# Splitting the softplus of a selective-scan layer into halves, and moving one more product per 32 states to GpSimd

## The chip, the cores and the metric

The kernel runs on one core of a Trainium2 chip. The metric is the device time of one execution, in microseconds (us). Three executions of the kernel before took 36,845.08, 36,864.03 and 36,884.56 us; the median is 36,864.03 us. The last of the three is the one that was profiled.

## The reference

Sixteen images of 64 x 64 pixels and 128 channels (fp32) go through four layers, each added to its input after a group norm. All four layers run for one image before the next one starts. Only layer 2 is touched here: four directional state-space scans (rows, columns, and both reversed), over 256 inner channels with 16 states each. Per direction:

```python
# u: (256 channels, 4096 steps), dt_raw: 8-rank projection of u
delta = jax.nn.softplus(dt_raw @ dt_w.T + dt_b)
dA    = exp(delta[..., None] * A)                  # 16 states per channel
h     = dA * h + (delta * u)[..., None] * b[:, None, :]
y     = sum over the 16 states of h * c
```

Softplus is computed as relu(v) + ln(1 + exp(-|v|)). Where exp(-|v|) is small, a short series takes the place of the logarithm.

## The kernel before, in words

**Layout.** 128 channels lie on the partitions; the 256 inner channels are two halves, h = 0 and 1, side by side. A direction's 4096 steps are cut into 8 chunks of 512. So an image has 4 x 8 = 32 chunks (index g), and a chunk has 16 states (index n): 512 units (u = 16 g + n), each with a 128x1024 tile. Over 16 images that is 8192 units in 256 pairs of chunks.

**A unit.** GpSimd (POOL in the rows) makes the drive, Q = du x B, at L601. ScalarE (ACT) writes exp(delta A) for both halves into PSUM (`decays`, two 128x512 activations). VectorE (DVE) runs the recurrence over 1024 columns (L1772, a tensor_tensor_scan). The result is multiplied by C: by DVE at L1779, or for the units named in `POOL_STATES` by POOL at L612 (`weigh`). TensorE (PE) adds the products up in PSUM by a matmul with the identity, two per unit. There is a ring of seven Q buffers. Each engine's program is a fixed list in program order; `scan2` writes it for each engine.

**What orders POOL.** At step u its list is: the product du = delta x u of the next chunk if n is 12 (L591); the drive of unit u+3; then, for a unit in `POOL_STATES`, its weigh. The weigh of u waits until the scan of u is done and ACT has read the last column of the state (`carry`, 128x2).

**What orders ACT.** At step u: the decays of u+1, a part of the next chunk's softplus if one is due, the `seam` of u+2 (it adds the state carried from the chunk before into one column of Q, so it waits for the drive of u+2), and the carry of u.

**The softplus of the next chunk** runs beside the scan of this one: ACT takes six steps, at n = 15, 0, 3, 5, 6 and 8, DVE one 128x1024 operation (`log_small2`, L1755) after unit 6, PE three matmuls per half (`sum_dt2`) before unit 9, and ACT copies the sum at n = 10 and 11. Layer 3 does the same for one half-size tile in another form (L1845 to L1848: a scalar_tensor_tensor, a one-column memset, a copy_predicated).

**The stretch ahead of the scan** (in `block2`) computes the convolution: PE the first 128 channels, 72 matmuls, and DVE the others, nine operations for each of eight row groups. The softplus of chunk 0 lies within it.

Of the kernel before, what the change touches and what calls it, by code (L numbers as in the profile page):

```python
# [68 lines left out]
def program(nc, x_in, consts, d, out):  # L69
# [6 lines left out]
    with ctx:  # L76
# [1075 lines left out]
        def _(e):  # L1152
# [140 lines left out]
            def softplus2(g, part):  # L1293


                at = 10 * g
                bias = [DTB2[:, 2 * (g // NCH) + h:2 * (g // NCH) + h + 1] for h in range(2)]
                if part == 0:
                    for h in range(2):
                        e.wait_ge(S2.dt_raw, 2 * g + h + 1)  # L1300
                        act(S2.TA[:, ch(h)], bank(7 - h), ACT.Abs, bias=bias[h]).then_inc(S2.softplus, 1)
                elif part == 1:
# [3 lines left out]
                    for h in range(2):  # L1306
                        act(S2.DT[g % 2][:, ch(h)], bank(7 - h), ACT.Relu, bias=bias[h]).then_inc(S2.softplus, 1)
                elif part == 2:
                    if g:
                        e.wait_ge(S2.dt_summed, 2 * g)  # L1310
                    e.wait_ge(S2.softplus, at + 2)
                    act(S2.LE, S2.TA, ACT.Exp, scale=-1.0).then_inc(S2.softplus, 1)
                    e.wait_ge(S2.softplus, at + 5)
                    act(S2.TA, S2.TA, ACT.Relu, bias=LIM[:, 3:4]).then_inc(S2.softplus, 1)
                elif part == 3:
                    e.wait_ge(S2.softplus, at + 6)
                    act(S2.MK, S2.TA, ACT.Exp, bias=LIM[:, 3:4], scale=-1.0).then_inc(S2.softplus, 1)
                    e.wait_ge(S2.softplus, at + 7)
                    act(S2.raw(), S2.both(S2.MK), ACT.Square, bias=vec["series"],
                        scale=3 ** -0.5).then_inc(S2.softplus, 1)  # L1320
                elif part == 4:
                    act(S2.LE, S2.LE, ACT.Relu, bias=LIM[:, 2:3]).then_inc(S2.softplus, 1)
                else:
                    e.wait_ge(S2.softplus, at + 9)
                    act(S2.LE, S2.LE, ACT.Ln, bias=vec["one"], scale=128 / 129).then_inc(S2.softplus, 1)
# [668 lines left out]
```

## Time and profile before

| | |
|---|---|
| median of three executions | 36,864.03 us |
| profiled execution, its own time | 36,884.56 us |
| its span, first to last instruction | 36,882.7 us |
| outside the span | 1.86 us |
| busy: PE / DVE / ACT / POOL | 31,182.5 / 31,959.7 / 24,679.3 / 28,596.0 us |
| mean granted TensorE clock | 0.921 of full speed |

"Busy" is time in which an engine executes; waits and semaphore work are not in it. Sixteen images take about 2305 us each. In rows of the timeline the first number is the start in us from the beginning of the span, the second the duration; where the next instruction of the same engine starts before start plus duration, the two overlap, so the pace of an engine is read from start to start.

### The profile page before, as it was taken

How to read it: one execution, taken by the hardware profiler on the slowest of the kernel's cores; microseconds unless marked ns; L12 is line 12 of the kernel's file. 1: busy time of each engine (PE TensorE's matmuls, PEld its weight loads, DVE VectorE, ACT ScalarE, POOL GpSimd, SP SyncE). 2: the span in 40 equal slices, each digit the busy share in tenths (PEclk: the TensorE clock that was granted, in tenths of full speed). 3: DMA queues.
4: the chain of work that ended last, by engine and by line, in shares of the span. 5: the costliest groups of instructions: out<-in, count | busy, mean ns of one | idle time of the engine just before them, and what ended most of it. 6: DMA issues, size and time to landing. Idle time of an engine off the chain costs nothing. (4 is left out here: it accounts for less than half of the span.)

```text
span 36882.7 us, 298078 instructions
## 1 busy us (share of the span) xinstructions
PE 31182.5 (85%) x69732; PEld 12933.9 (35%) x69732; DVE 31959.7 (87%) x22739; ACT 24679.3 (67%) x46805; POOL 28596.0 (78%) x13244
## 2 busy tenths in 40 slices
PE   8888888888888888888888888888888888888888
PEld 3333333333333333333333333333333333333333
DVE  8969889698896988969889798896988969889698
ACT  6757667576675766757667576675766757667576
POOL 6949869498694986949869497694976949769497
PEclk9999999999999999999999999999999999999999
DMA  3424434244342443424434244342433424434244
GB/s 118 164 96 163 143 115 164 95 164 143 117 164 96 164 143 116 163 95 164 143 116 164 97 164 142 117 164 95 164 140 119 164 95 164 141 119 163 96 164 140
DMA packets 1387462, 5030.81 MB, mean 136 GB/s; under 512 B 164272, under 2 KB 165816, under 8 KB 1381440
## 3 DMA queue, kind: packets, MB, share of 16 engines
q1 hardware_dynamic: 1385536, 5010.20, 39.1%
q8 instruction: 590, 9.67, 0.1%
q14 instruction: 1336, 10.94, 0.1%
HBM read 4938.25 MB, written 71.30 MB: 136 GB/s over the span
## 5 line engine op out<-in xcount | busy, mean ns | idle before, releaser
L712 PE MATMUL PS<-WORK,CST 128*128 128x512 f32 x37568 | 18564.5, 641 | 3435.7 <-POOL WORK L612 1542.5
L601 POOL TENSOR_TENSOR WORK<-WORK,XN 128x1024 f32<-128x1024 f32 x7024 | 16408.1, 2363 | 252.3 <-ACT BIG L1157 252.3
L712 PEld LDWEIGHTS PS<-WORK,CST 128*128 128x128 f32 x37568 | 7456.4, 204 | 14479.7 <-issue 11148.6
L1157 ACT ACTIVATE PS<-WORK,AN 128x512 f32<-128x512 f32 x17408 | 11314.4, 680 | 936.3 <-DVE WORK L1779 200.4
L1772 DVE TENSOR_TENSOR_SCAN PS<-PS,HST,WORK 128x1024 f32<-128x1024 f32 x4224 | 9905.0, 2345 | 171.8 <-ACT PS L1157 160.8
L1772 DVE TENSOR_TENSOR_SCAN WORK<-PS,HST,WORK 128x1024 f32<-128x1024 f32 x1920 | 4497.6, 2343 | 30.8 <-ACT PS L1157 30.8
L1157 ACT ACTIVATE WORK<-HST,WORK,AT 128x1 f32<-128x1 f32 x6144 | 2329.4, 379 | 1864.6 <-POOL WORK L601 1824.6
L1779 DVE TENSOR_TENSOR WORK<-PS,WORK 128x1024 f32<-128x1024 f32 x2624 | 3214.0, 1225 | 90.5
L682 POOL MEMSET XN<- 128x66 f32 x32 | 4.9, 153 | 4018.5 <-DVE SM L1650 3833.9
L612 POOL TENSOR_TENSOR WORK<-WORK,CWIDE 128x1024 f32<-128x1024 f32 x1296 | 3063.0, 2363 | 13.3 <-DVE WORK L1772 13.3
L712 PE MATMUL PS<-QLAST,CST 128*128 128x512 f32 x4672 | 2523.5, 667 | 580.7 <-POOL QLAST L612 307.7
L1779 DVE TENSOR_TENSOR WORK<-PS,CWIDE 128x1024 f32<-128x1024 f32 x2208 | 2704.7, 1225 | 76.2
L601 POOL TENSOR_TENSOR QLAST<-WORK,XN 128x1024 f32<-128x1024 f32 x1168 | 2760.4, 2363 | 0.0
L1157 ACT ACTIVATE WORK<-PS 128x512 f32<-128x512 f32 (+2 forms) x2240 | 1308.0, 598 | 1658.7 <-PE PS L712 1116.1
L1157 ACT ACTIVATE HST<-PS 128x2 f32<-128x2 f32 x5600 | 912.2, 163 | 2202.5 <-DVE WORK L1779 1451.2
L612 POOL TENSOR_TENSOR WORK<-WORK 128x1024 f32<-128x1024 f32 x896 | 2116.2, 2362 | 346.4 <-issue 176.9
L591 POOL TENSOR_TENSOR WORK<-WORK,BIG 128x1024 f32<-128x1024 f32 x512 | 1337.7, 2613 | 998.1 <-ACT WORK L1157 998.1
L712 PE MATMUL PS<-XN,TAP 128*128 128x512 f32 x4608 | 2074.9, 603 | 34.6 <-DVE XN L1666 34.6
L651 POOL TENSOR_TENSOR WORK<-WORK 128x512 f32<-128x512 f32 x1024 | 1275.1, 1268 | 839.6 <-DMA WORK<-xbc_rows 771.8
L712 PE MATMUL PS<-BIG,XP 128*40 128x512 f32 x2304 | 1571.3, 805 | 281.3 <-ACT BIG L1157 281.3
L1157 ACT ACTIVATE WORK<-WORK,LIM 128x1024 f32<-128x1024 f32 x1536 | 1749.0, 1139 | 17.2
L1157 ACT ACTIVATE WORK<-PS,DTB 128x512 f32<-128x512 f32 x2304 | 1448.9, 672 | 417.9 <-PE PS L712 417.7
(186 smaller groups left out, 34655.9 us busy)
## 6 DMA issues: line engine op xcount, KB each, us to landing
XN<-xbc_rows SPq DMA_DIRECT2D x4096, 512.0 KB, 3.7
WORK<-xbc_rows SPq DMA_DIRECT2D x2816, 512.0 KB, 4.4
CWIDE<-xbc_rows SPq DMA_DIRECT2D x2304, 512.0 KB, 3.8
BIG<-in_spec_dram SPq DMA_DIRECT2D x32, 2048.0 KB, 12.0
X<-in_x_dram SPq DMA_DIRECT2D x68, 512.0 KB, 4.2
xbc_rows<-L0S SPq DMA_DIRECT2D x512, 64.0 KB, 3.4
out_dram<-X SPq DMA_DIRECT2D x64, 512.0 KB, 4.0
xbc_rows<-WORK SPq DMA_DIRECT2D x128, 32.0 KB, 1.6
```

The lines of the kernel that those rows point to most:

```text
L591: nc.gpsimd.tensor_tensor(S.like(S.DU[g % 2], g), S.like(S.DT[g % 2], g), S.cols(BIG1, g), MUL).then_inc(S.du_ready, 1)
L601: nc.gpsimd.tensor_tensor(S.both(S.Q[u % 7]), S.both(S.DU[u // SN % 2]), S.wide(S.BW, u).unsqueeze(1).to_broadcast([P, 2, NT]), MUL).then_ ...
L612: nc.gpsimd.tensor_tensor(q, q, S.wide(S.CW, u).unsqueeze(1).to_broadcast([P, 2, NT]), MUL).then_inc(S.weighed_pool, 1)
L651: nc.gpsimd.tensor_tensor(S.Q[u % 6], S.DU[u // SN3 % 2], S.wide(S.BW, u), MUL).then_inc(S.drive, 1)
L682: nc.gpsimd.memset(XN3[:, 0, :], 0.0).then_inc(frame_zero, 1)
L712: return nc.tensor.matmul(o, w, r, start=start, stop=stop)
L1157: return nc.scalar.activation(o, i, f, **k)
L1772: V.tensor_tensor_scan(o, a, b, HST2[:, first:first + 1] if c else 0.0, MUL, ADD).then_inc(S.scanned, 1)
L1779: V.tensor_tensor(S.both(S.Q[u % 7]), PS[:, lo:lo + 2, :], S.wide(S.CW, u).unsqueeze(1).to_broadcast([P, 2, NT]), MUL).then_inc(S.weighed_ ...
```

## The change

- `POOL_STATES` goes from ten to eleven units of every 32. It was 1, 4, 7, 10, 13 in both chunks of a pair; now it is 1, 4, 7, 9, 11, 13 in the even chunk and 1, 4, 7, 10, 13 (17, 20, 23, 26, 29) in the odd one.
- The softplus is computed by halves. For each half ACT runs six 128x512 activations (Abs, Exp, Relu, a mask by Relu, Square, Ln). The series result replaces the logarithm by a predicated copy on DVE, as in layer 3, and no longer by a clamped sum; so PE adds two tiles per half and not three.
- ACT's second Exp of a half waits for DVE's steps on the half before it, since E is one half-size buffer. DVE's steps come after unit 4 (half 0) and unit 9 (half 1), PE's sums before units 6 and 9, ACT's copies at n = 9 and 11. The row projection, the step projection and the copy of the rows move one unit earlier.
- Two constants and their tile columns go, and the small row tile R moves to another place in SBUF.

```diff
-POOL_STATES = (1, 4, 7, 10, 13, 17, 20, 23, 26, 29)
+POOL_STATES = (1, 4, 7, 9, 11, 13, 17, 20, 23, 26, 29)
...
-                s.LE, s.TA, s.MK = (take(w) for _ in range(3))
-                s.R = L0S[:, 0:NT]
+                s.LE = take(w)
+                s.TA, s.E, s.MK, s.R = (take(NT) for _ in range(4))
...
             def sum_dt2(g, h):
 
-                e.wait_ge(S2.softplus, 10 * (g + 1))
-                e.wait_ge(S2.dt_steps, g + 1)
+                e.wait_ge(S2.softplus, 12 * g + 6 * h + 6)
+                e.wait_ge(S2.dt_steps, 4 * g + 2 * h + 2)
                 mm(bank(7 - h), EYE, S2.DT[g % 2][:, ch(h)], True, False)
-                mm(bank(7 - h), EYE, S2.MK[:, ch(h)], False, False)
                 mm(bank(7 - h), EYE, S2.LE[:, ch(h)], False, True).then_inc(S2.dt_summed, 1)
...
+            def softplus2(g, h, part):
+
+                at = 12 * g + 6 * h
+                raw = bank(7 - h)
+                bias = DTB2[:, 2 * (g // NCH) + h:2 * (g // NCH) + h + 1]
                 if part == 0:
+                    e.wait_ge(S2.dt_raw, 2 * g + h + 1)
+                    act(S2.TA, raw, ACT.Abs, bias=bias).then_inc(S2.softplus, 1)
+                    if 2 * g + h:
+                        e.wait_ge(S2.dt_steps, 2 * (2 * g + h))
+                    e.wait_ge(S2.softplus, at + 1)
+                    act(S2.E, S2.TA, ACT.Exp, scale=-1.0).then_inc(S2.softplus, 1)
                 elif part == 1:
...
+                    act(S2.DT[g % 2][:, ch(h)], raw, ACT.Relu, bias=bias).then_inc(S2.softplus, 1)
+                    e.wait_ge(S2.softplus, at + 2)
+                    act(S2.MK, S2.E, ACT.Relu, bias=vec["edge"], scale=-1.0).then_inc(S2.softplus, 1)
+                else:
+                    e.wait_ge(S2.softplus, at + 3)
+                    act(raw, S2.E, ACT.Square, bias=vec["series"], scale=3 ** -0.5).then_inc(S2.softplus, 1)
                     if g:
+                        e.wait_ge(S2.dt_summed, 2 * g + h - 1)
+                    act(S2.LE[:, ch(h)], S2.E, ACT.Ln, bias=vec["one"]).then_inc(S2.softplus, 1)
...
+                        if n in (0, 3):
+                            softplus2(g + 1, 0, 1 + n // 3)
+                        if n in (5, 6, 8):
+                            softplus2(g + 1, 1, (n - 4) // 2)
+                        if n in (9, 11):
+                            copy_dt2(g + 1, (n - 9) // 2)
...
-            def log_small2(g):
-
-                e.wait_ge(S2.softplus, 10 * g + 8)
-                V.scalar_tensor_tensor(S2.both(S2.MK), S2.raw(), 13.0 / 16, S2.both(S2.MK), ADD, MUL).then_inc(S2.dt_steps, 1)
+            def log_small2(g, h):
+
+                raw = bank(7 - h)
+                e.wait_ge(S2.softplus, 12 * g + 6 * h + 6)
+                V.scalar_tensor_tensor(raw, raw, 13.0 / 16, S2.E, ADD, MUL).then_inc(S2.dt_steps, 1)
+                e.wait_ge(S2.dt_steps, 4 * g + 2 * h + 1)
+                V.memset(SM[:, 12:13], 0.0)
+                V.copy_predicated(S2.LE[:, ch(h)], S2.MK.bitcast(mybir.dt.uint32), raw).then_inc(S2.dt_steps, 1)
...
-                        if n == 6:
-                            log_small2(g + 1)
+                        if n == 4:
+                            log_small2(g + 1, 0)
+                        if n == 9:
+                            log_small2(g + 1, 1)
```

**GpSimd's list in an even chunk**, before: from the weigh of unit 7 to the weigh of unit 13. L601 is a drive, L612 a weigh, L591 the du product; XN holds B, CWIDE or WORK the C rows, QLAST is the seventh Q buffer.

```order
L612 TENSOR_TENSOR WORK<-WORK,CWIDE 128x1024
L601 TENSOR_TENSOR WORK<-WORK,XN 128x1024 x3
L612 TENSOR_TENSOR WORK<-WORK 128x1024
L601 TENSOR_TENSOR WORK<-WORK,XN 128x1024
L591 TENSOR_TENSOR WORK<-WORK,BIG1 128x1024
L601 TENSOR_TENSOR WORK<-WORK,XN 128x1024
L601 TENSOR_TENSOR QLAST<-WORK,XN 128x1024
L612 TENSOR_TENSOR WORK<-WORK,CWIDE 128x1024
```

The same stretch in the changed kernel, from the weigh of unit 7 to that of unit 13 (drives are L594, weighs L605, du L584 there):

```order
L605 TENSOR_TENSOR WORK<-WORK,CWIDE 128x1024
L594 TENSOR_TENSOR WORK<-WORK,XN 128x1024 x2
L605 TENSOR_TENSOR QLAST<-QLAST,WORK 128x1024
L594 TENSOR_TENSOR WORK<-WORK,XN 128x1024 x2
L605 TENSOR_TENSOR WORK<-WORK 128x1024
L584 TENSOR_TENSOR WORK<-WORK,BIG1 128x1024
L594 TENSOR_TENSOR WORK<-WORK,XN 128x1024
L594 TENSOR_TENSOR QLAST<-WORK,XN 128x1024
L605 TENSOR_TENSOR WORK<-WORK,CWIDE 128x1024
```

Between the two outer weighs stood one weigh (of unit 10), and now there are two (of units 9 and 11).

**DVE's list in the same chunk**, before: from the weigh of unit 5 to the scan of unit 10, with the softplus step (L1755) after unit 6. A scan stands as SCALAR_TENSOR_TENSOR at L1772; a scan with no L1779 behind it is weighed by GpSimd.

```order
L1779 TENSOR_TENSOR WORK<-PS,CWIDE 128x1024
L1772 SCALAR_TENSOR_TENSOR PS<-PS,HST2,WORK 128x1024
L1779 TENSOR_TENSOR WORK<-PS,CWIDE 128x1024
L1755 SCALAR_TENSOR_TENSOR WORK<-PS,WORK 128x1024
L1772 SCALAR_TENSOR_TENSOR WORK<-PS,HST2,WORK 128x1024
L1772 SCALAR_TENSOR_TENSOR PS<-PS,HST2,WORK 128x1024
L1779 TENSOR_TENSOR WORK<-PS,WORK 128x1024
L1772 SCALAR_TENSOR_TENSOR PS<-PS,HST2,QLAST 128x1024
L1779 TENSOR_TENSOR QLAST<-PS,WORK 128x1024
L1772 SCALAR_TENSOR_TENSOR WORK<-PS,HST2,WORK 128x1024
```

In the changed kernel, from the end of half 0's steps (after unit 4) to those of half 1 (after unit 9); scans are L1764, weighs L1771:

```order
L1747 COPY_PREDICATED WORK<-WORK,PS 128x512
L1764 SCALAR_TENSOR_TENSOR PS<-PS,HST2,WORK 128x1024
L1771 TENSOR_TENSOR WORK<-PS,CWIDE 128x1024
L1764 SCALAR_TENSOR_TENSOR PS<-PS,HST2,WORK 128x1024
L1771 TENSOR_TENSOR WORK<-PS,CWIDE 128x1024
L1764 SCALAR_TENSOR_TENSOR WORK<-PS,HST2,WORK 128x1024
L1764 SCALAR_TENSOR_TENSOR PS<-PS,HST2,WORK 128x1024
L1771 TENSOR_TENSOR WORK<-PS,WORK 128x1024
L1764 SCALAR_TENSOR_TENSOR QLAST<-PS,HST2,QLAST 128x1024
L1744 SCALAR_TENSOR_TENSOR PS<-PS,WORK 128x512
L1746 MEMSET SM 128x1
L1747 COPY_PREDICATED WORK<-WORK,PS 128x512
```

Unit 9 has lost its weigh on DVE, and one 128x1024 step has become twice three small ones.

## Rows read from the trace of the kernel before

**Rows 1.** Busy time in the scan of the third image: PE, PEld, DVE, ACT, POOL; clock, DMA.
```profile
4990.00:6590.00 1600.00, 1371.86 (x2721) 528.76 (x2720) 1572.03 (x868) 1204.83 (x2362) 1582.92 (x681) 0.93 0.47 163
```

**Rows 2.** Waits of DVE, then of POOL, in that stretch: total, times, longest.
```profile
DVE PS L1772 <- ACT PS L1157: 12.5, 29, 0.8
...
POOL WORK L612 <- issue: 10.5, 20, 0.8
POOL WORK L612 <- DVE PS L1772: 4.4, 3, 2.2
```

**Rows 3.** Timeline of DVE in the scan: start, duration, line, operation.
```profile
5979.19 2.35 DVE L1772 TENSOR_TENSOR_SCAN PS<-PS,HST,WORK 128x1024 f32<-128x1024 f32 x1
...
5982.72 2.35 DVE L1772 TENSOR_TENSOR_SCAN PS<-PS,HST,WORK 128x1024 f32<-128x1024 f32 x1
...
5988.80 2.36 DVE L1772 TENSOR_TENSOR_SCAN PS<-PS,HST,WORK 128x1024 f32<-128x1024 f32 x1 [0.22 <-ACT PS L1157]
...
5995.86 2.35 DVE L1772 TENSOR_TENSOR_SCAN WORK<-PS,HST,WORK 128x1024 f32<-128x1024 f32 x1
5998.12 2.34 DVE L1772 TENSOR_TENSOR_SCAN PS<-PS,HST,WORK 128x1024 f32<-128x1024 f32 x1
...
6005.16 1.21 DVE L1755 SCALAR_TENSOR_TENSOR WORK<-PS,WORK 128x1024 f32<-128x1024 f32 x1
6006.29 2.34 DVE L1772 TENSOR_TENSOR_SCAN WORK<-PS,HST,WORK 128x1024 f32<-128x1024 f32 x1
...
6107.96 1.22 DVE L1755 SCALAR_TENSOR_TENSOR WORK<-PS,WORK 128x1024 f32<-128x1024 f32 x1
```

**Rows 4.** Timeline of POOL in the scan.
```profile
6019.12 2.36 POOL L612 TENSOR_TENSOR WORK<-WORK 128x1024 f32<-128x1024 f32 x1 [0.52 <-issue]
6021.44 2.35 POOL L601 TENSOR_TENSOR WORK<-WORK,XN 128x1024 f32<-128x1024 f32 x1
6023.75 2.35 POOL L591 TENSOR_TENSOR WORK<-WORK,BIG 128x1024 f32<-128x1024 f32 x1
```

**Rows 5.** The du product over the whole run: count | busy, mean ns | idle before.
```profile
L591 POOL TENSOR_TENSOR WORK<-WORK,BIG 128x1024 f32<-128x1024 f32 x512 | 1337.7, 2613 | 998.1 <-ACT WORK L1157 998.1
```

**Rows 6.** Timeline of layer 3: its softplus steps on DVE, and POOL beside them.
```profile
6740.38 0.67 DVE L1845 SCALAR_TENSOR_TENSOR PS<-PS,WORK 128x512 f32<-128x512 f32 x1
6741.10 1.28 POOL L659 TENSOR_TENSOR WORK<-WORK,CWIDE 128x512 f32<-128x512 f32 x1
6741.10 0.73 DVE L1848 COPY_PREDICATED WORK<-WORK,PS 128x512 f32<-128x512 uint32 x1
6741.12 0.06 DVE L1847 MEMSET SM<- 128x1 f32 x1
6741.72 1.22 DVE L1863 TENSOR_TENSOR_SCAN PS<-PS,WORK 128x512 f32<-128x512 f32 x1
```

**Rows 7.** All predicated copies of the run: ns min/median/max, first and last start.
```profile
L1848 DVE COPY_PREDICATED WORK<-WORK,PS x128: 720/732/747, 2104.2 to 36833.3; 128x512 f32<-128x512 uint32 x128
```

**Rows 8.** Timeline of ACT around one unit: seam, then two decays.
```profile
6018.52 0.38 ACT L1157 ACTIVATE WORK<-HST,WORK,AT 128x1 f32<-128x1 f32 x1
...
6018.80 0.19 ACT L1157 ACTIVATE HST<-WORK 128x2 f32<-128x2 f32 x1
6018.89 1.29 ACT L1157 ACTIVATE PS<-WORK,AN 128x512 f32<-128x512 f32 x2
```

**Rows 9.** Timeline ahead of the scan: softplus of chunk 0, PE's sum, the first scan.
```profile
4898.65 2.42 ACT L1157 ACTIVATE WORK<-PS,DTB 128x512 f32<-128x512 f32 x4
...
4905.56 1.23 DVE L1755 SCALAR_TENSOR_TENSOR WORK<-PS,WORK 128x1024 f32<-128x1024 f32 x1 [5.79 <-ACT PS L1157]
...
4907.79 1.28 ACT L1157 ACT_TABLE_LOAD   x1
...
4914.01 5.31 PE L712 MATMUL PS<-WORK,CST 128*128 128x512 f32 x12
...
4950.31 2.30 DVE L1772 TENSOR_TENSOR_SCAN PS<-PS,WORK 128x1024 f32<-128x1024 f32 x1 [18.25 <-ACT PS L1157]
```

More of the change, by code:

```diff
@@ L6 @@
-import math
 import numpy as np
@@ L930, in scan2 @@
                     if g + 1 < KDIR * NCH:
+                        if n == 6:
+                            sum_dt2(g + 1, 0)
                         if n == 9:
-                            for h in range(2):
-                                sum_dt2(g + 1, h)
+                            sum_dt2(g + 1, 1)
                     else:
@@ L936, in scan2 @@
                     if g + 2 < KDIR * NCH:
-                        if n == 11:
+                        if n == 10:
                             for h in range(2):
                                 rows2(g + 2, h)
-                        if n == 13:
+                        if n == 12:
                             for h in range(2):
@@ L1291, in split2 @@
                 act(S2.R[0:40, :], bank(7)[0:40, :], ACT.Copy).then_inc(S2.rows_copied, 1)
-            def softplus2(g, part):
-                at = 10 * g
-                bias = [DTB2[:, 2 * (g // NCH) + h:2 * (g // NCH) + h + 1] for h in range(2)]
+            def softplus2(g, h, part):
+                at = 12 * g + 6 * h
+                raw = bank(7 - h)
+                bias = DTB2[:, 2 * (g // NCH) + h:2 * (g // NCH) + h + 1]
                 if part == 0:
-                    for h in range(2):
-                        e.wait_ge(S2.dt_raw, 2 * g + h + 1)
-                        act(S2.TA[:, ch(h)], bank(7 - h), ACT.Abs, bias=bias[h]).then_inc(S2.softplus, 1)
+                    e.wait_ge(S2.dt_raw, 2 * g + h + 1)
[4 more added lines that the diff above has]
+                    act(S2.E, S2.TA, ACT.Exp, scale=-1.0).then_inc(S2.softplus, 1)
                 elif part == 1:
@@ L1305, in softplus2 @@
                         e.wait_ge(S2.du_ready, g - 1)
-                    for h in range(2):
-                        act(S2.DT[g % 2][:, ch(h)], bank(7 - h), ACT.Relu, bias=bias[h]).then_inc(S2.softplus, 1)
-                elif part == 2:
-                    if g:
[L1310 to L1325, printed above, removed]
+                    act(S2.DT[g % 2][:, ch(h)], raw, ACT.Relu, bias=bias).then_inc(S2.softplus, 1)
[4 more added lines that the diff above has]
+                    act(raw, S2.E, ACT.Square, bias=vec["series"], scale=3 ** -0.5).then_inc(S2.softplus, 1)
+                    if g:
+                        e.wait_ge(S2.dt_summed, 2 * g + h - 1)
+                    act(S2.LE[:, ch(h)], S2.E, ACT.Ln, bias=vec["one"]).then_inc(S2.softplus, 1)
             def copy_dt2(g, h):
@@ L1407, in scan2 @@
                 decays(0)
-                softplus2(1, 0)
+                softplus2(1, 0, 0)
                 for u in range(S.units):
@@ L1424, in scan2 @@
                     if g + 2 < KDIR * NCH:
-                        if n == 13:
+                        if n == 12:
                             split2(g + 2)
                         if n == 15:
-                            softplus2(g + 2, 0)
+                            softplus2(g + 2, 0, 0)
                     if u + 2 < S.units and S.of(u + 2)[1]:
@@ L1456, in block2 @@
                         exp_and_log()
-                        for part in range(6):
-                            softplus2(0, part)
+                        for h in range(2):
+                            for part in range(3):
+                                softplus2(0, h, part)
                     if j == 4:
@@ L1610, in _ @@
             e.wait_ge(weights_in, NLOADS)
-            e.wait_ge(lim_set, 4)
+            e.wait_ge(lim_set, 2)
             for t in (AN2, AN3):
@@ L1808, in block2 @@
                     if j == 4:
-                        log_small2(0)
+                        log_small2(0, 0)
+                        log_small2(0, 1)
                 scan2()
```

10 lines of the change are left out of this document (1 added, 9 removed).

## The prediction, as it was put on record

> **What bounds the kernel now.** I read the busy shares first: DVE 87% and POOL 78% of the whole span, no engine full. Then the stages. In the third image's scan POOL is busy 1582.9 us of 1600 and DVE 1572.0, while PE has 1371.9 and ACT 1204.8 [rows 1]. The low share of the whole is an average over stages in which POOL rests; in the scan both POOL and DVE are full. The waits say the same: in those 1600 us DVE waits for ACT's decays in 29 places, 12.5 us in all, and POOL before its weighs for 10.5 + 4.4 us [rows 2]. So each of the two has about 1% of slack.
>
> The timeline gives each engine's pace, start to start. DVE: a unit that it weighs itself takes 5982.72 − 5979.19 = 3.53 us, one that POOL weighs 5998.12 − 5995.86 = 2.26, the softplus step 6006.29 − 6005.16 = 1.13 [rows 3]. POOL: each 128x1024 product 2.31 us (2.32 for the weigh, 2.31 for the drive) [rows 4]; the du product has two durations, 2.61 on average, so 2.57 start to start once the 0.04 of overlap of its neighbours is taken off [rows 4, 5].
>
> A pair of chunks (32 units) asks of DVE 22 × 3.53 + 10 × 2.26 + 2 × 1.13 = 102.5 us, and of POOL 42 × 2.31 + 2 × 2.57 = 102.2. Two softplus steps that stand a pair apart start at 6005.16 and 6107.96: 102.80 us [rows 3]. The two loads are equal to 0.3%, and the period is hardly above them. Whatever adds work to both makes the scan longer; what adds to one alone also does.
>
> **The change, part by part.**
>
> *One weigh from DVE to POOL, in 256 pairs.* DVE gives back 3.53 − 2.26 = 1.27 us each, −325 us. POOL takes one product more, 2.31 us each, +591 us. Nothing hides it: POOL's 1% of waits comes from its weighs waiting for scans.
>
> *The softplus by halves, on DVE.* Layer 3 has exactly these operations at this size. From the start of the scalar_tensor_tensor to the next scan: 6741.72 − 6740.38 = 1.34 us, with the memset beside the copy [rows 6]. Two halves, 2.68, in place of 1.13 is +1.55 us a chunk. Of an image's 32 chunks 31 lie in the scan, 496 in all: +769 us. With the weigh, DVE's list grows by 769 − 325 = +444 us.
>
> *On ACT.* Four half-size and six full-size activations a chunk become twelve half-size. A half-size one is 2.42 / 4 = 0.6 us [rows 9], so ACT's work falls. ACT is not full (75%), so I cost this at nothing. Its cover is the scan of the unit before; if an ACT step comes late, the decays behind it in its list are late and DVE waits for them, as it does now for 0.22 us [rows 3]. Between ends, from the waits: if all of that went, 12.5 us an image, −200 us; if each chunk had one more late half-size step of 0.7 us, +347 us. I take 0. The new wait of ACT at n = 5 (Exp for DVE's steps after unit 4) has the decays of unit 6 and the Abs ahead of it, 1.29 + 0.6 us [rows 8, 9], against 1.34 for the steps; so it is over when ACT comes to it. What is queued behind it is the seam of unit 7 and the decays of unit 7.
>
> *On PE.* Two of six matmuls of `sum_dt2` go: 5.31 / 3 = 1.77 us a chunk [rows 9]. In the scan PE has 14% to spare, so that is worth nothing. Ahead of the scan it is worth all of it: PE runs the convolution there without a gap up to ACT's last activation, and the first scan waits for that, 18.25 us [rows 9]. 16 × 1.77 = −28 us. There ACT's twelve steps take 12 × 0.6 = 7.3 us plus one handover to DVE and back, and had 4907.79 − 4898.65 = 9.1 before; DVE's own steps fall where it waited 5.79 us. PE asks for the result at 4914.01, 6 us later. So that stretch loses nothing. R's new place and the moved projections only change what already has slack of a unit.
>
> *The order of the two lists.* This is the part that totals don't show. In the even chunk POOL now has the weighs of 7, 9 and 11, then du and the drive of 15. The weigh of 7 can't start before DVE's scan of 7 ends. From there POOL has nine products up to the end of drive 15, 8 × 2.31 + 2.57 = 21.05 us. The carry stands ahead of it, 0.25, and a drive has the seam, a carry and the decays behind it on ACT before the scan can start, 0.38 + 0.19 + 1.29 = 1.9 us [rows 8]. Together 23.2 us. DVE, from the end of scan 7 to the start of scan 15, has 4 × 3.53 + 3 × 2.26 + 1.34 = 22.2. So it waits 1.0 us. Before, the same link was 7 × 2.31 + 2.57 + 0.25 + 1.9 = 20.9 against 5 × 3.53 + 2 × 2.26 = 22.2, and was open by 1.3. From scan 15 round to the end of scan 7 of the next pair DVE goes on at full pace. The period by this chain is DVE's whole list, 102.5 + 4 × 1.34 − 2 × 1.13 − 1.27 = 104.3, plus 1.0, plus the stall of 0.22 in both chunks [rows 3]: 105.8, against 102.80: +3.0 us a pair. One chunk in eight has no seam and no carry, where POOL's own +2.31 stands. 256 × (7/8 × 3.0 + 1/8 × 2.31) = +746 us.
>
> **The sum.** POOL alone: 591 − 28 = +563. The chain: 746 − 28 = +718. The chain supposes that every link is met exactly in every pair; the rows beside POOL's pace are sure. I take +640 us, half way. On the profiled execution that is 36,884.6 + 640 = 37,525; its time is 20.5 us above the median of the three runs, so the forecast is 36,864 + 640 = **37,500 us**, 1.7% slower. Its own range is +500 to +800.
>
> The Trainium skill has a rule that speaks against this change (SBUF — State Buffer, "Who interferes with whom"): a VectorE instruction with two SBUF inputs and a GpSimd instruction that reads SBUF exclude each other for a whole instruction. Where the predicated copy's target counted as its second input, it would be one. This case's trace disagrees so far: the copy beside a POOL product takes 0.73 us, and POOL 1.28 [rows 6], and all 128 copies lie between 720 and 747 ns [rows 7].
>
> **The rivals.**
>
> 1. *DVE sets the pace and its waits go.* POOL's lead swallows its added weigh, and ACT's smaller steps clear the stall: 444 − 200 − 28 = +216, 37,080; with the stalls kept +416, 37,280. For it: today's period is nearer DVE's sum. Against: POOL's list has no 2.31 us of slack a pair, only 1% of 103, 1.0. 12%.
>
> 2. *ACT's late steps.* Twelve steps that each wait for the one before, copies at n = 9 and 11 that wait for PE and DVE, take 0.7 us more in every chunk: +640 + 347 = 37,850. For it: DVE's only waits are for ACT. Against: ACT has 25% of rest. 18%.
>
> 3. *The copy and POOL hold one another.* Place: the two predicated copies of each chunk, 992 in the scan, each of which would find a POOL product running. At half a product, 1.15 us each, +1141 us on top: 38,640. It decides if the copy's duration shows it. Against it rows 6 and 7. 3%.
>
> 4. *The other side: PE sets the pace.* If it were the sums (PE 86% busy) that hold the Q ring and so the drives, then two matmuls fewer would shorten each chunk by 1.77 us: −878 − 28, 35,960, faster. The point from which it decides is where POOL's drives wait for PE's sums. Against: no such wait stands among POOL's rows, only weighs waiting [rows 2]. 3%.
>
> 5. *It all comes to nothing:* the leads absorb everything and rest was larger than I see, within 0.2%. 2%.
>
> **How the numbers follow.** The forecast holds 62%. About 0.2% (74 us) is what a measurement of this kernel can tell from no change. Slower by more: 62 + 12 + 18 + 3 = 95%; same 2%; faster 3%. For 8 in 10 the range takes in the forecast's own range and most of rivals 1 and 2: 37,250 to 37,820.
>
> **What would show it.** POOL's busy time in a scan stays near 99% of a stretch that is about 40 us longer an image. The time between the second steps of two chunks a pair apart is 105 to 106 us, not 102.8. Each half's steps on DVE take 1.34 us. DVE starts to wait for decays near units 15 to 17 of a pair, where ACT's seam has waited for a drive; if DVE's only waits stay at n = 2, the chain is wrong and POOL alone holds. The first scan of an image comes 1.8 us earlier after the start of its layer. The forecast is wrong if the pair's period is under 104 us (POOL can't then have had its 45 products of 2.31), or over 107 (a wait that I don't list), or if the predicated copy or POOL's products have longer durations than now.

## The result, and the profile after

The changed kernel took 37,443.87, 37,455.13, 37,465.07 and 37,474.51 us: median 37,460.1. The kernel before, four executions, had a median of 36,873.5. The ratio is 1.016, with a 95% interval of 1.0147 to 1.0172. So it is slower by 587 us. The profiled execution took 37,456.65 us, its span is 37,454.9.

First the page of the changed kernel, busy time of each engine:

```profile
PE 30637.5 (82%) x67684; PEld 12543.2 (33%) x67684; DVE 32390.7 (86%) x25043; ACT 23954.3 (64%) x47829; POOL 29180.5 (78%) x13498
```

DVE has 431.0 us more than before (31,959.7) and POOL 584.5 more (28,596.0). Predicted were +444 and +591. PE has 545 less and ACT 725 less. The work moved as counted; what remains is how it became time.

The same stretch of the third image's scan, the kernel before first and the changed one second (columns: wall time, then PE, PEld, DVE, ACT, POOL busy, clock, DMA share, GB/s):

```profile
5100.00:6500.00 1400.00, 1200.36 (x2378) 460.39 (x2378) 1374.39 (x758) 1055.85 (x2067) 1384.49 (x596) 0.93 0.47 164
```

```profile
5100.00:6500.00 1400.00, 1149.83 (x2227) 434.19 (x2226) 1365.11 (x861) 991.79 (x2068) 1380.93 (x595) 0.92 0.46 160
```

POOL is as full as before (98.6% against 98.9%), DVE a little less full (97.5% against 98.2%), and there is less PE work in the same wall time: the scan goes slower, and both full engines have got a little more rest. The waits of the changed kernel in this scan, 5100 to 6600 us (engine, tile, line, what it waited for: us in total, times, longest):

```profile
DVE PS L1764 <- ACT PS L1150: 20.5, 25, 1.5
DVE WORK L1764 <- ACT PS L1150: 2.9, 3, 1.0
DVE PS L1764 <- POOL WORK L594: 1.7, 5, 0.4
...
POOL WORK L605 <- DVE WORK L1764: 17.3, 19, 1.3
POOL QLAST L605 <- DVE QLAST L1764: 2.6, 2, 1.3
```

And DVE's waits in the kernel before, in the same 1500 us:

```profile
DVE PS L1772 <- ACT PS L1157: 12.3, 28, 0.8
DVE WORK L1772 <- ACT PS L1157: 2.2, 3, 0.9
DVE PS L1772 <- ACT HST L1157: 0.9, 1, 0.9
```

That is 15.4 us before, in waits of at most 0.9; now it is 25.1, and single waits reach 1.5. The timeline of DVE in one even chunk of the changed kernel (start, duration, line, operation; in brackets the idle time before it):

```profile
6099.83 0.67 DVE L1744 SCALAR_TENSOR_TENSOR PS<-PS,WORK 128x512 f32<-128x512 f32 x1
6100.55 0.74 DVE L1747 COPY_PREDICATED WORK<-WORK,PS 128x512 f32<-128x512 uint32 x1
6100.57 0.06 DVE L1746 MEMSET SM<- 128x1 f32 x1
6101.18 2.35 DVE L1764 TENSOR_TENSOR_SCAN PS<-PS,HST,WORK 128x1024 f32<-128x1024 f32 x1
...
6133.55 2.36 DVE L1764 TENSOR_TENSOR_SCAN PS<-PS,HST,QLAST 128x1024 f32<-128x1024 f32 x1 [0.82 <-ACT PS L1150]
...
6143.58 2.36 DVE L1764 TENSOR_TENSOR_SCAN PS<-PS,HST,WORK 128x1024 f32<-128x1024 f32 x1 [0.59 <-ACT PS L1150]
...
6205.57 0.67 DVE L1744 SCALAR_TENSOR_TENSOR PS<-PS,WORK 128x512 f32<-128x512 f32 x1
```

The half's steps take 6101.18 − 6099.83 = 1.35 us. The first of them stands 6205.57 − 6099.83 = 105.74 us after itself a pair later. And the scan at 6133.55, which is unit 15, waited 0.82 us. POOL's own timeline shows why (L594 drive, L605 weigh, L584 du):

```profile
6110.93 2.35 POOL L605 TENSOR_TENSOR WORK<-WORK,CWIDE 128x1024 f32<-128x1024 f32 x1 [0.42 <-DVE WORK L1764]
6113.24 4.67 POOL L594 TENSOR_TENSOR WORK<-WORK,XN 128x1024 f32<-128x1024 f32 x2
6117.87 2.35 POOL L605 TENSOR_TENSOR WORK<-WORK 128x1024 f32<-128x1024 f32 x1
6120.17 4.67 POOL L594 TENSOR_TENSOR WORK<-WORK,XN 128x1024 f32<-128x1024 f32 x2
6124.79 2.35 POOL L605 TENSOR_TENSOR WORK<-WORK 128x1024 f32<-128x1024 f32 x1
6127.10 2.35 POOL L584 TENSOR_TENSOR WORK<-WORK,BIG 128x1024 f32<-128x1024 f32 x1
6129.41 2.34 POOL L594 TENSOR_TENSOR QLAST<-WORK,XN 128x1024 f32<-128x1024 f32 x1
...
6174.63 2.36 POOL L605 TENSOR_TENSOR WORK<-WORK 128x1024 f32<-128x1024 f32 x1 [1.26 <-DVE WORK L1764]
```

The weigh of unit 7 waits for its scan (0.42). It is the first of nine products without a gap, up to the end of drive 15 at 6131.75. Behind it come ACT's seam, carry and decays:

```profile
6131.79 0.39 ACT L1150 ACTIVATE QLAST<-HST,QLAST,AT 128x1 f32<-128x1 f32 x1 [3.23 <-POOL QLAST L594]
6132.08 0.19 ACT L1150 ACTIVATE HST<-WORK 128x2 f32<-128x2 f32 x1
6132.17 1.28 ACT L1150 ACTIVATE PS<-WORK,AN 128x512 f32<-128x512 f32 x2
```

and the scan 1.8 us after the drive. The row at 6174.63 is the other side of the loop: POOL, ahead by then, waits 1.26 us for the scan of unit 26.

To see where the time went I averaged, over the 16 images of each profiled execution, the durations of the stages, and over 240 pairs (all but the first of each image; the period over the 224 of them that have a next one) the idle time of DVE ahead of each scan and of POOL ahead of each weigh, by unit. These averages are worked out from the two traces:

| per image, us | before | after | x 16 |
|---|---|---|---|
| group-norm sums of layer 2 to its first scan | 94.07 | 92.22 | −30 |
| first to last scan | 1648.44 | 1688.43 | +640 |
| rest of layer 2 behind the last scan | 83.08 | 81.61 | −24 |
| layer 3 (its code is unchanged) | 264.56 | 263.70 | −14 |
| layers 0 and 1 | 212.86 | 212.83 | 0 |

Together +572, and the two spans differ by 572.2.

| per pair, us | before | after |
|---|---|---|
| period | 103.46 | 105.97 |
| DVE idle | 1.04: unit 2 0.33, unit 18 0.36, others 0.35 | 1.78: unit 15 0.96, 16 0.11, 17 0.20, 18 0.50 |
| POOL idle | 1.08: unit 10 0.58, 26 0.50 | 1.28: unit 7 0.18, 26 1.07 |

The average of 0.96 at unit 15 hides different cases. In the two directions by rows the du product takes 2.35 us; POOL waits 0.43 for scan 7, and DVE then waits 0.84 at unit 15. In the two by columns du takes 2.87; POOL has no wait at weigh 7, which starts only 0.07 later behind the scan, and DVE waits 1.45. So the wait at unit 15 grows with a product in the link, as it should if the link makes it. In the first pair of a direction it is only 0 to 0.33; there DVE waits at 16 and 17 too. One pair by columns, DVE's scan 15 and then POOL from weigh 7:

```profile
5604.15 2.36 DVE L1764 TENSOR_TENSOR_SCAN PS<-PS,HST,WORK 128x1024 f32<-128x1024 f32 x1 [1.46 <-ACT PS L1150]
```

```profile
5580.95 2.38 POOL L605 TENSOR_TENSOR QLAST<-QLAST,CWIDE 128x1024 f32<-128x1024 f32 x1
...
5597.15 2.90 POOL L584 TENSOR_TENSOR WORK<-WORK,BIG 128x1024 f32<-128x1024 f32 x1
5599.98 2.38 POOL L594 TENSOR_TENSOR WORK<-WORK,XN 128x1024 f32<-128x1024 f32 x1
```

### The profile page after: what moved, and what is told of

The parts are those of the page before. It is cut to its first block and busy times, and to the rows that moved or that the text cites. A ratio compares the mean times of both kernels' runs of the same rounds, so it can differ in the third digit from the quotient of the medians.

```text
span 37454.9 us, 298300 instructions
## 1 busy us (share of the span) xinstructions
PE 30637.5 (82%) x67684; PEld 12543.2 (33%) x67684; DVE 32390.7 (86%) x25043; ACT 23954.3 (64%) x47829; POOL 29180.5 (78%) x13498
## 5 line engine op out<-in xcount | busy, mean ns | idle before, releaser
L705 PE MATMUL PS<-WORK,CST 128*128 128x512 f32 x35520 | 18064.6, 651 | 4497.2 <-POOL WORK L605 2574.4
L594 POOL TENSOR_TENSOR WORK<-WORK,XN 128x1024 f32<-128x1024 f32 x7024 | 16419.3, 2366 | 250.2 <-ACT BIG L1150 250.2
L705 PEld LDWEIGHTS PS<-WORK,CST 128*128 128x128 f32 x35520 | 7066.0, 207 | 15395.2 <-issue 11016.3
L1764 DVE TENSOR_TENSOR_SCAN PS<-PS,HST,WORK 128x1024 f32<-128x1024 f32 x4048 | 9492.4, 2345 | 335.8 <-ACT PS L1150 325.0
L1764 DVE TENSOR_TENSOR_SCAN WORK<-PS,HST,WORK 128x1024 f32<-128x1024 f32 x2096 | 4908.1, 2342 | 63.1 <-ACT PS L1150 62.5
L605 POOL TENSOR_TENSOR WORK<-WORK,CWIDE 128x1024 f32<-128x1024 f32 x1296 | 3062.7, 2363 | 65.5 <-DVE WORK L1764 59.3
L1771 DVE TENSOR_TENSOR WORK<-PS,WORK 128x1024 f32<-128x1024 f32 x2416 | 2959.4, 1225 | 83.3
L605 POOL TENSOR_TENSOR WORK<-WORK 128x1024 f32<-128x1024 f32 x1104 | 2607.6, 2362 | 343.5 <-DVE WORK L1764 343.5
L1771 DVE TENSOR_TENSOR WORK<-PS,CWIDE 128x1024 f32<-128x1024 f32 x2208 | 2704.6, 1225 | 76.1
L594 POOL TENSOR_TENSOR QLAST<-WORK,XN 128x1024 f32<-128x1024 f32 x1168 | 2763.7, 2366 | 0.0
L1150 ACT ACTIVATE WORK<-PS 128x512 f32<-128x512 f32 (+2 forms) x2752 | 1585.3, 588 | 1087.7 <-PE PS L705 542.4
L584 POOL TENSOR_TENSOR WORK<-WORK,BIG 128x1024 f32<-128x1024 f32 x512 | 1342.5, 2622 | 968.5 <-ACT WORK L1150 968.5
L1150 ACT ACTIVATE WORK<-PS,DTB 128x512 f32<-128x512 f32 x2304 | 1538.6, 668 | 397.7 <-PE PS L705 397.5
L1764 DVE TENSOR_TENSOR_SCAN PS<-PS,HST,QLAST 128x1024 f32<-128x1024 f32 x688 | 1613.1, 2345 | 46.6 <-ACT PS L1150 41.2
```

Source lines behind the costliest of these rows:

```text
L584: nc.gpsimd.tensor_tensor(S.like(S.DU[g % 2], g), S.like(S.DT[g % 2], g), S.cols(BIG1, g), MUL).then_inc(S.du_ready, 1)
L594: nc.gpsimd.tensor_tensor(S.both(S.Q[u % 7]), S.both(S.DU[u // SN % 2]), S.wide(S.BW, u).unsqueeze(1).to_broadcast([P, 2, NT]), MUL).then_ ...
L605: nc.gpsimd.tensor_tensor(q, q, S.wide(S.CW, u).unsqueeze(1).to_broadcast([P, 2, NT]), MUL).then_inc(S.weighed_pool, 1)
L705: return nc.tensor.matmul(o, w, r, start=start, stop=stop)
L1150: return nc.scalar.activation(o, i, f, **k)
L1764: V.tensor_tensor_scan(o, a, b, HST2[:, first:first + 1] if c else 0.0, MUL, ADD).then_inc(S.scanned, 1)
```

## The experiments

All pages and times are of one core, as above; each run was timed against the kernel before on the same chip. "Idle" and "period" are the averages just described.

### The halves with the old weighs

```diff
-POOL_STATES = (1, 4, 7, 9, 11, 13, 17, 20, 23, 26, 29)
+POOL_STATES = (1, 4, 7, 10, 13, 17, 20, 23, 26, 29)
```

> The changed kernel with the ten weighs of before: the softplus part alone. DVE's list of a pair is 22 x 3.53 + 10 x 2.26 + 4 x 1.34 = 105.6 us, POOL's is 102.2, as before. Theory 'lists and link' (DVE's and POOL's lists, and the link from POOL's weigh of unit 7 to the drive of 15): the link is open, DVE's list decides, +769 - 28 = +741 us, 37,600 us, which is slower than the changed kernel. Rival 'POOL's list alone sets the time': nothing but the 28 us ahead of the scan, 36,850. Rival 'ACT's late steps cause the loss': as slow as the changed kernel or a little less, 37,400 to 37,460, and DVE's waits for decays stay at 1.4 us a pair.

Median 37,235.2 us against 36,865.9: ratio 1.010 [1.0083, 1.0117], +369 us. The largest group of scans on the page of this run (count | busy, mean ns | idle before):

```profile
L1764 DVE TENSOR_TENSOR_SCAN PS<-PS,HST,WORK 128x1024 f32<-128x1024 f32 x4224 | 9901.3, 2344 | 3.7 <-ACT PS L1150 3.7
```

DVE has no rest (idle 0.03 us a pair), POOL has 2.80. DVE alone sets the pace; its list here is 102.5 + 4 × 1.34 − 2 × 1.13 = 105.6, on average 0.24 less (one chunk in eight, the first of a direction, has scans of 2.28 us in place of 2.34), and the period is 105.24. So the list was right. But the kernel before did not run at 102.80 a pair, it ran at 103.46, of which DVE stood idle for 1.04. That rest vanishes when DVE's list grows past POOL's. The list grows by 3.1, the time by 1.8. No theory had this, and all three missed: +741 counted the growth and forgot the rest that it eats, 1.04 × 256 = 266 us of the 372 that it is too high.

### Eleven weighs with the old softplus

```diff
-POOL_STATES = (1, 4, 7, 10, 13, 17, 20, 23, 26, 29)
+POOL_STATES = (1, 4, 7, 9, 11, 13, 17, 20, 23, 26, 29)
```

(on the kernel before)

> The kernel before with only the eleventh weigh (units 9 and 11 in place of 10): the weigh part alone. POOL's list is 104.5 us a pair, DVE's 102.5 - 1.27 = 101.2. 'Lists and link': the link is closed on DVE's side by 23.2 - 20.9 = 2.3 us, so 101.2 + 2.3 + 0.4 = 103.9 by the link and 104.5 by POOL's list; POOL decides, and the pair grows from the 103.2 measured to 104.5 or 104.9: +330 to +440 us, 37,200 to 37,310. 'DVE's list alone sets the time': -325 us, 36,550. 'POOL's added product counts in full over today's waits': +591, 37,460.

Median 37,325.3 us: 1.0126 [1.0109, 1.0143], +459. The scans on the page, then the timeline at unit 15 of one pair:

```profile
L1772 DVE TENSOR_TENSOR_SCAN PS<-PS,HST,WORK 128x1024 f32<-128x1024 f32 x4048 | 9492.5, 2345 | 714.6 <-ACT PS L1157 707.2
```

```profile
6112.26 2.36 DVE L1772 TENSOR_TENSOR_SCAN PS<-PS,HST,QLAST 128x1024 f32<-128x1024 f32 x1 [2.12 <-ACT PS L1157]
```

DVE is idle 4.02 us a pair, 2.02 of it at unit 15 and 0.60 at unit 12. The period is 105.35, and POOL, with a list of 104.5, idles 0.68 of it, nearly all at unit 26. So POOL's list does not quite decide alone, and the time lies a little above the 330 to 440 us that were expected. The link from weigh 7 to drive 15 closes here with 2 us and not 1, since DVE's list in between is shorter by 1.34 (no step of half 1 lies in it). This half of the change costs +459, the other +369; together they cost 587, not 828, for each raises the same shared pace.

### The changed kernel, weighs spread evenly

```diff
-POOL_STATES = (1, 4, 7, 9, 11, 13, 17, 20, 23, 26, 29)
+POOL_STATES = (1, 4, 7, 10, 13, 16, 19, 22, 25, 28, 31)
```

> The changed kernel with its eleven weighs spread evenly, units 1, 4, 7, ... 31. Both lists stay as in the changed kernel, 104.3 (DVE) and 104.5 us (POOL) a pair; only the link from the weigh of 7 to the drive of 15 changes: one weigh fewer on POOL in it, so it is open by about 1 us. 'Lists and link': the period falls from 105.7 to 104.7 or 104.9 us, -200 to -260 us against the changed kernel, 37,200 to 37,260, and the wait of DVE at unit 15 is gone. 'POOL's list alone': no change, 37,460.

Median 37,166.4 us: 1.0082 [1.0065, 1.0099], 294 us less than the changed kernel. That is a little more than was expected. The same work is done on each engine; only the places differ. The larger of two groups of DVE's waits in 1500 us, and POOL's only one:

```profile
DVE PS L1764 <- ACT PS L1150: 9.3, 11, 1.6
...
POOL WORK L605 <- issue: 0.9, 3, 0.4
```

The period is 104.70. POOL's list is 43 × 2.31 + 2 × 2.57 = 104.5 and it idles 0.44, of which all but 0.10 is one wait of 5.1 us at the last weigh of an image. No wait is left at unit 15; DVE waits 0.62 at unit 17. An image's scan is 18.15 us shorter (1688.43 − 1670.28), so of the +640 in the scan 290 is the price of the places. The other 350 stays where the weighs are spread: there POOL's longer list sets the pace. The run moves the weighs of the odd chunk as well, so it does not show that all of the 290 is the link; the wait at unit 15, which is gone, was 0.96 × 256 = 246 us. That link is the weighs of 7, 9 and 11 with du in one run of POOL's list.

### The PE matmuls put back

```diff
+                mm(bank(7 - h), EYE, S2.DT[g % 2][:, ch(h)], True, True)
```

(ahead of the first matmul of each half's sum, so that PE has three again; the next matmul starts the sum anew, so its product is dropped)

> The changed kernel with the first identity matmul of each half of the softplus sum made twice (the first one a finished sum of its own, which the second overwrites): PE does the six matmuls of before. Theory: worth 1.77 us ahead of each scan and nothing within it, +28 us against the changed kernel, 37,490. Rival 'PE's sums hold the ring of Q buffers': +1.77 us in each of 496 chunks more, +880 us, 38,340.

Median 37,448.7 us: 1.0165 [1.0149, 1.018]; the changed kernel's was 1.016. In the scan nothing changes: 1688.55 us an image against 1688.43. Ahead of it an image has 94.05 against 92.22, +1.83, where one matmul set of 1.77 us was expected. So both statements on PE stand: worth nothing in the scan, worth its whole length ahead of it. The 29 us of all images do not show in the total, because the rest of layer 2 behind the scan was 79.53 an image against 81.61. That stage has the same code in both; what moves it was not found.

### Relu of the softplus one unit later, in the kernel before

```diff
-                        if n in (0, 3, 5, 6, 8):
-                            softplus2(g + 1, 1 + (0, 3, 5, 6, 8).index(n))
+                        if n in (1, 3, 5, 6, 8):
+                            softplus2(g + 1, 1 + (1, 3, 5, 6, 8).index(n))
```

> The kernel before with ACT's two Relu activations of the softplus at n = 1 in place of n = 0. In its trace DVE waits 0.33 and 0.36 us a pair at n = 2 for the decays, which stand behind Abs (n = 15) and Relu (n = 0) on ACT. Theory 'DVE's list plus its waits': those waits go and nothing comes in their place, -0.7 x 256 = -180 us, 36,690. Rival 'POOL's list (102.2 us a pair) and its own waits (1.1 us) are as near, so DVE's wait only changes its place': between -50 us and no change, 36,820 to 36,870.

Median 36,840.2 us against 36,851.1, ratio 0.9997 [0.9988, 1.0006]: no difference. DVE's waits at units 2 and 18 (0.33 and 0.36) are gone, and stand at 5 and 21 (0.28 and 0.25) and elsewhere; idle 1.02 a pair against 1.04. The waits of DVE in the kernel before are not a cost of that step. Something else gives DVE this much rest, and the late step only says where it is taken. The second theory held.

### No softplus step on DVE

```diff
-                    act(S2.raw(), S2.both(S2.MK), ACT.Square, bias=vec["series"],
-                        scale=3 ** -0.5).then_inc(S2.softplus, 1)
+                    act(S2.TA, S2.MK, ACT.Square).then_inc(S2.softplus, 1)
...
-                e.wait_ge(S2.dt_steps, g + 1)
+                mm(bank(7 - h), NEGH[:, :], S2.TA[:, ch(h)], False, False)
...
-                        if n == 9:
+                        if n == 8:
```

(on the kernel before; `log_small2` is gone, NEGH is the identity times −0.5, and ACT's last part is due at n = 7)

> The kernel before with the series of the small values on PE: ACT squares the clamped value (SBUF to SBUF), PE adds it with a weight of -1/2 as a fourth tile of the sum (the third-order term of the series is left out, at most 1.6e-7), and DVE's step L1755 is gone. ACT's last step is at n = 7 and PE's sum before unit 8. POOL's list stays 102.2 us a pair, DVE's falls by 2 x 1.13 to 100.0. 'Two lists': POOL alone decides, from 103.2 to 102.3 or 102.7, -130 to -230 us, plus 28 us ahead of the scan for two more matmuls: 36,670 to 36,770. 'DVE's list alone': -578 + 28, 36,320. 'PE gets in the way' (eight matmuls for six, 6.9 us in one piece ahead of the sum of unit 8): slower than 36,870.

Median 36,630.4 us: 0.9941 [0.9926, 0.9957], −221 us, a little faster than 'two lists' had it. The third-order term of the series is left out, here and in the five runs below that have no step on DVE. The period is 102.69; POOL idles only 0.26 and its list is 102.2. DVE idles 2.44, of which 1.11 at unit 15 and 0.86 at unit 31: both are drives behind the du product. POOL sets the pace. The page, for comparison with the next runs:

```profile
L1768 DVE TENSOR_TENSOR_SCAN PS<-PS,HST,WORK 128x1024 f32<-128x1024 f32 x4224 | 9902.3, 2344 | 418.8 <-ACT PS L1158 410.4
```

### The same with nine weighs

```diff
-POOL_STATES = (1, 4, 7, 10, 13, 17, 20, 23, 26, 29)
+POOL_STATES = (1, 5, 8, 12, 15, 19, 22, 26, 29)
```

> As the run before, and POOL weighs nine units of 32 (1, 5, 8, 12, 15, 19, 22, 26, 29): POOL's list is 41 x 2.31 + 2 x 2.57 = 99.9 us, DVE's 23 x 3.52 + 9 x 2.26 = 101.3. 'Two lists': DVE decides, 101.3 to 101.8, against 103.2 now: -360 to -490 us, plus 28: 36,410 to 36,540, faster than both kernels. If the link or ACT or PE costs what it did before (1.0 us a pair of waits), 102.3: -230 + 28, 36,660.

Median 36,696.6 us: 0.996 [0.9945, 0.9976], 66 us more than with ten, and slower than both numbers expected. The period is 102.71 with POOL idle for 2.60 and DVE for 1.38 (0.73 at unit 16, 0.47 at 31). POOL's list is a product shorter and DVE's 1.27 longer, and the time stays: neither list decides, the links between them do. DVE's larger wait, at unit 16, is for the drive that stands behind du and the weigh of 12 on POOL.

### The kernel before, weighs placed around du

```diff
-POOL_STATES = (1, 4, 7, 10, 13, 17, 20, 23, 26, 29)
+POOL_STATES = (1, 4, 7, 9, 15, 17, 20, 23, 25, 31)
```

> The kernel before with its ten weighs moved so that the du product (n = 12 and 28) counts as one of them: units 1, 4, 7, 9, 15, 17, 20, 23, 25, 31. Both lists keep their sums, 102.2 us a pair. In the trace of before POOL waits 0.58 us at the weigh of 10 and 0.50 at 26, and DVE at 12 to 18 and at 2. Theory 'waits come from the bunch of a weigh, du and a weigh': POOL's work is even now, and the period falls from 103.4 to 102.5 or 102.8, -150 to -230 us, 36,620 to 36,700. Rival 'the waits come from ACT alone': no change within 50 us, 36,850. If the two weighs at 7 and 9, or 23 and 25, make a link of their own as in the changed kernel, +1 us a pair, 37,100.

Five rounds: 36,636.4 us against 36,857.8, ratio 0.9937 [0.9924, 0.9951], −221 us. Between units 9 and 15, where POOL has du, it has no weigh. The scans on its page:

```profile
L1772 DVE TENSOR_TENSOR_SCAN PS<-PS,HST,WORK 128x1024 f32<-128x1024 f32 x4224 | 9897.1, 2343 | 52.5 <-ACT PS L1157 52.2
```

And its largest waits in one scan, 5100 to 6550 us:

```profile
DVE PS L1772 <- ACT PS L1157: 6.9, 14, 1.6
...
POOL WORK L612 <- issue: 2.3, 6, 1.3
```

DVE idles 0.44 a pair and POOL 0.70 (0.25 without a wait of 6.9 us at the last weigh of an image), and the period is 102.59, where DVE's list is 102.5 and POOL's 102.2. So most of the 1% of slack of both came from the places of the weighs. My reading is that du beside the weighs of 10 and 13 made POOL late, DVE then waited, and later POOL waited for DVE; the run moves four weighs at once and does not tell them apart. With the same work and one line changed, 0.6% of the kernel's time goes.

### No step on DVE, weighs around du, ten and nine

```diff
+POOL_STATES = (1, 4, 7, 9, 15, 17, 20, 23, 25, 31)
...
+POOL_STATES = (1, 4, 7, 9, 15, 18, 22, 25, 31)
```

(two kernels, each the one without DVE's step with one of these lines)

> The kernel without DVE's step, with the same ten units: POOL's list 102.2, DVE's 100.0, measured 102.7 a pair with POOL's waits at 0.26 us. POOL is full already, so by 'two lists' nothing but those 0.26 us can go: -60 us at most, 36,570 to 36,630.

> The kernel without DVE's step and with nine weighs, now at 1, 4, 7, 9, 15, 18, 22, 25, 31. Lists 99.9 (POOL) and 101.3 (DVE); with the weighs at 5, 12 and others the pair took 102.7, POOL waiting 1.5 us at 5 and DVE 0.7 at 16. Theory 'bunches': 101.5 to 102.0, -180 to -310 us against that run, 36,390 to 36,520, the fastest of all. Rival 'the two engines wait for each other wherever the weighs stand': unchanged, 36,700.

Ten weighs: 36,825.9 us, 0.9991 [0.9981, 1.0], 195 us more than the same kernel with the old places. This expectation missed. Nine weighs: 36,549.6, 0.9914 [0.9899, 0.9929], −308 us, the fastest of the study, a little short of what was expected. (It leaves out the third-order term; the fastest kernel that computes everything is the one before this, 36,636.4.) The scans of the two, ten first:

```profile
L1768 DVE TENSOR_TENSOR_SCAN PS<-PS,HST,WORK 128x1024 f32<-128x1024 f32 x4224 | 9913.0, 2347 | 259.1 <-ACT PS L1158 232.3
L1768 DVE TENSOR_TENSOR_SCAN WORK<-PS,HST,WORK 128x1024 f32<-128x1024 f32 x1920 | 4497.6, 2343 | 231.2 <-ACT PS L1158 231.2
```

```profile
L1768 DVE TENSOR_TENSOR_SCAN PS<-PS,HST,WORK 128x1024 f32<-128x1024 f32 x4416 | 10352.6, 2344 | 71.5 <-ACT PS L1158 69.8
L1768 DVE TENSOR_TENSOR_SCAN WORK<-PS,HST,WORK 128x1024 f32<-128x1024 f32 x1728 | 4047.5, 2342 | 99.8 <-ACT PS L1158 99.8
```

With ten, DVE idles 2.97 a pair, most of it at units 15, 31, 12, 21 and 5, and in 1450 us of a scan ACT waits for PE, with the copies of the rows (L0S) and of the sums (most of WORK):

```profile
ACT L0S L1158 <- PE PS L713: 97.3, 27, 4.8
ACT WORK L1158 <- PE PS L713: 96.9, 99, 4.9
```

These waits do not tell the two apart: the kernel without DVE's step and with the old places, 195 us faster, has nearly as much of them.

```profile
ACT L0S L1158 <- PE PS L713: 82.8, 27, 4.9
...
ACT WORK L1158 <- PE PS L713: 79.3, 107, 2.7
```

With nine, the period is 102.24: DVE's list without the step and with one more weigh is 102.5 − 2.26 + 1.27 = 101.5, on average 0.24 less, and it idles 1.00.

### PE's two sums in two units

```diff
-                            for h in range(2):
-                                sum_dt2(g + 1, h)
+                            sum_dt2(g + 1, 0)
+                        if n == 9:
+                            sum_dt2(g + 1, 1)
```

(on each of the two kernels above; both sums stood before unit 8)

> The kernel without DVE's step and with the ten weighs around du, which took 103.45 us a pair where its sum list (POOL) is 102.2 and where ACT waited for PE 97 + 97 us in 1450. PE's two softplus sums stand before units 8 and 9 in place of both before 8. Theory 'the eight matmuls in one piece (6.9 us) make the sum of unit 8 and ACT's copies late, and the decays behind the copies with them': the period falls by 0.5 to 1.0, -130 to -250 us, 36,580 to 36,700. Rival 'the two close weighs at 7 and 9 and at 23 and 25 do it': unchanged, 36,825.

> The fastest kernel so far (no step on DVE, nine weighs around du, 102.24 us a pair against DVE's list of 101.3) with the same split of PE's sums. By the first theory the waits of DVE at 12 and 15 (0.9 us a pair) get smaller: -50 to -200 us, 36,350 to 36,500. By the rival: 36,550.

Ten weighs 36,845.6 us, 0.9996 [0.9986, 1.0006], where it was 36,825.9: the eight matmuls at one place were not what made it late. Nine weighs 36,631.7, 0.9939 [0.9922, 0.9956], 82 us worse than unsplit, where 50 to 200 better was expected; DVE's wait has gathered at unit 13 (1.24 of 1.33), and at 13 and 29 with ten (1.33 and 1.26). Why ten weighs around du are good with the step on DVE (36,636) and bad without it (36,826) stays open. The step's removal, the sum at n = 8 and ACT's part at n = 7 came together, and they were not taken apart.

## Why the prediction was right, and where a step was off

**What bounds it: held.** Both engines are full in the scan, and the period follows their lists. With DVE's list alone grown (first run) the period is that list; with evenly spread weighs it is POOL's.

**One weigh to POOL, and the halves on DVE: held.** Counted +444 and +591 of busy time, found +431 and +584.5. The halves' steps take 1.35 us (1.34 from layer 3 [rows 6]).

**ACT: held at 0, as far as this can be told.** No wait of DVE appeared at units 5 or 6, where the new wait for DVE's steps stands. ACT's late steps (the second rival) did not come: with 0.7 us more in each chunk the period would have been 105.8 + 1.4 = 107.2. In the first run, which has all twelve steps, DVE waits for ACT 0.4 us in 1500 us of a scan:

```profile
DVE PS L1764 <- ACT PS L1150: 0.4, 2, 0.2
```

That also answers the first rival: DVE did set the pace and its waits did go, when the halves stood alone. The added weigh put them back. One reading under that rival was short: 12.5 us "in all" is one of three groups of DVE's waits, and the others, 2.2 and 0.9, make it 15.6, so the most to be gained was 250 us and not 200.

**PE: held.** −28 ahead of the scan was −30, and the run with the matmuls put back returned 1.83 us an image there and nothing in the scan. The fourth rival (PE sets the pace) fell with it.

**The link: held in place, and nearly in size.** Weigh 7 to drive 15 was to close by 1.0 us; DVE waits 0.96 at unit 15. It also was to keep the stalls of 0.22 at units 2 and 18; 18 has 0.50 and 2 is gone, and 0.31 at units 16 and 17 was in no term. DVE's waits were counted as 1.44 and are 1.78, and its list is 0.24 under the 104.3 counted (the shorter scans of a direction's first chunk). The sum made 105.8, and it is 105.97 on average and 105.74 in the pair shown.

**The step that was off: what the growth is counted from.** "105.8, against 102.80: +3.0 us a pair" took the period before from one pair. That pair was a fast one; the average is 103.46, 0.66 more. The end was forecast at 102.80 + 746 / 256 = 105.71 and is 105.97, 0.26 more, which takes back a part. The growth is 105.97 − 103.46 = 2.51, and 2.51 × 256 = 643, where 746 stood. That term was mis-sized by 100 us. The lower end, +591 for POOL alone, has the same fault: evenly spread, the added weigh and the halves cost 1670.28 − 1648.44 = 21.84 us an image, +349, since POOL's rest went into it. That rest fell from 1.08 us a pair to 0.10 (the last pair of an image left out), and 591 − 0.98 × 256 = 340.

So the place and the kind of the loss were right, and that the number is only 40 us off is in part luck. The forecast took half way between the two ends as if one or the other held, 668 in the scan. In fact the chain held, from a slower start, and gave 640.

**What the sum lacked:** −24 us behind the scan and −14 in layer 3. With them and the −30 ahead of the scan it is 640 − 68 = 572 on the profiled executions. The predicted 37,500 us is 40 above the measured median. The run with the matmuls put back also ended that stage earlier, by another 2.1 us an image, with the scan as long; so it does not hang on the scan's pace alone. What sets it is open.

**The copy and POOL.** All predicated copies of layer 2 (ns min/median/max, first and last start), and POOL's drives beside them:

```profile
L1747 DVE COPY_PREDICATED WORK<-WORK,PS x1024: 720/736/756, 298.8 to 37046.6; 128x512 f32<-128x512 uint32 x171
```

```profile
L594 POOL TENSOR_TENSOR WORK<-WORK,XN 128x1024 f32<-128x1024 f32 x7024 | 16419.3, 2366 | 250.2 <-ACT BIG L1150 250.2
```

No copy of 1024 took over 756 ns (the copies of layer 3 in the kernel before: 747 [rows 7]), while POOL was busy 98.6% of the time beside them in the stretch above, and a drive takes 2366 ns on average. It was 2363 before, on this row of the kernel before's page:

```profile
L601 POOL TENSOR_TENSOR WORK<-WORK,XN 128x1024 f32<-128x1024 f32 x7024 | 16408.1, 2363 | 252.3 <-ACT BIG L1157 252.3
```

The third rival fell. By the Trainium skill (SBUF — State Buffer, "Who interferes with whom") a VectorE instruction with two SBUF inputs would exclude GpSimd's reads. These rows say that a predicated copy with mask and target in SBUF and its data in PSUM isn't such an instruction: a copy that had to wait for a product to end would have been longer by up to the 2.3 us of that product. A copy with its data in SBUF too was not run.

## What to carry to other kernels

Where two engines are nearly full, write down what each does in one period, sum the two lists, and compare the sums with the measured period averaged over the whole stretch, not over one repetition. What the period has above the longer list is mostly a link between them, and the unit at which waits gather says where to look. Work moved to one engine has to be spread so that no run of its list, with every other product on it counted (here du), is longer than what its partner does meanwhile; here the places alone were worth 294 us in the changed kernel, 221 in the kernel before and 147 with nine weighs and no step on DVE. It is no sure rule: with ten weighs and no step on DVE the same move cost 195 us, and why is open. A wait that stands at one step is no proof that this step costs it: moved by one unit, it turned up elsewhere with the same total.

## What was not expected of the hardware

In these runs the predicated copy and POOL's products don't disturb each other, to within 9 ns of the longest copy and 3 ns of a product's mean. And a stage whose code is the same in two kernels can differ by 1.5 to 3.5 us an image (83.08, 81.61 and 79.53 us behind the scan in the kernel before, the changed one and the one with the matmuls put back), which is as much as some of the terms that were being measured; a term of 30 us was only to be seen in its own stage.
